# Register loops written out, and the query groups of attention 1 in four steps: an eight-layer cross-attention kernel

## The diff under test

Every register loop becomes a Python loop, so its body is written out once for each turn: in `context_prep`, `attend_turned`, `attend_heads` (SP), `attention`, `gated_mlp` and `moe_layer`. In attention 1 the four query groups of the next pair are asked for in steps 1, 5, 7 and 12, one each and always before the turn; the last group, instead of the first, waits for the output of the pair before to have left `a1m_ps_q`, and the projection waits for one query group fewer.

```diff
-            with sp.Fori(1, NP) as i:
+            for i in range(1, NP):
...
-            with pe.Fori(1, NP) as i:
+            for i in range(1, NP):
                 pair(i, False)
...
-            with eng.Fori(1, NP - 2) as i:
+            for i in range(1, NP - 2):
                 for h in range(4):
                     half(i, h)
...
-    ask_at, tail = {1: (0, 1), 5: (2,), 7: (3,)}, 4
+    ask_at, tail = {1: 0, 5: 1, 7: 2, 12: 3}, 4
...
                 n = nq * i + q
                 if up(n):
                     pe.wait_ge(q_kept, n)
-                if q == 0 and up(i - 2):
-                    pe.wait_ge(out_kept, i - 2)
+                if q == nq - 1 and up(i - 1):
+                    pe.wait_ge(out_kept, i - 1)
...
                 pe.wait_ge(o_kept, 6 * (i + 1))
-                pe.wait_ge(q_kept, nq * (min(i + 3, NP + 1) if isinstance(i, int) else i + 3))
+                pe.wait_ge(q_kept, min(nq * (i + 3) - 1, nq * (NP + 1)))
...
-                asks = ask_at.get(u, ()) if live(i, u, 0) else ()
-                for q in asks[:1]:
-                    queries(i + 1, q)
+                if live(i, u, 0) and u in ask_at:
+                    queries(i + 1, ask_at[u])
                 if live(i, u, 1):
                     turn(*((i, u - 1) if u > 0 else (i - 1, nu - 1)))
-                for q in asks[1:]:
-                    queries(i + 1, q)
-
...
                     denominator(i, u)
-                    for q in ask_at.get(u, ()):
-                        queries(i + 1, 1 - b, q)
+                    if u in ask_at:
+                        queries(i + 1, 1 - b, ask_at[u])
...
-                with eng.Fori(peel, ng - 1) as i:
+                for i in range(peel, ng - 1):
                     for u in range(nu):
                         step(i, u)
...
-                with pe.Fori(1, NC) as c:
+                for c in range(1, NC):
                     chunk(c, False)
...
-            with dve.Fori(1, NC - 1) as c:
+            for c in range(1, NC - 1):
                 chunk(c, False)
```

More of the change, by code:

```diff
@@ L205, in _ @@
             pair(0, True)
-            with dve.Fori(1, NP) as i:
+            for i in range(1, NP):
                 pair(i, False)
@@ L210, in _ @@
         def _(act):
-            with act.Fori(0, NP) as i:
+            for i in range(0, NP):
                 for h in range(2):
@@ L1470, in _ @@
                 load(0, True)
-                with sp.Fori(1, ng - 1) as i:
+                for i in range(1, ng - 1):
                     load_turned(i + 1, False)
@@ L1484, in split @@
                         low_part(pool, i, h)
-                with pool.Fori(0, ng) as i:
+                for i in range(0, ng):
                     split(i)
@@ L2148, in _ @@
                 chunk(0, True)
-                with act.Fori(1, NC) as c:
+                for c in range(1, NC):
                     chunk(c, False)
@@ L2155, in _ @@
             def _(pool):
-                with pool.Fori(0, NC) as c:
+                for c in range(0, NC):
                     for k in range(packs):
@@ L2181, in _ @@
                 chunk(0, True)
-                with dve.Fori(1, NC) as c:
+                for c in range(1, NC):
                     chunk(c, False)
```

## What the kernel has to compute

```python
x = x + _L0_xattn_ref(_layernorm(x), ctx_768, ...)
x = x + _L0_ffn_ref(_layernorm(x), ...)
x = x + _L1_xattn_ref(_layernorm(x), ctx_768, ...)
x = x + _L1_ffn_ref(_layernorm(x), ...)
x = x + _L2_xattn_ref(_layernorm(x), ctx_768, mask, ...)
x = x + _L2_ffn_ref(_layernorm(x), ...)
x = x + _L3_xattn_ref(_layernorm(x), ctx_768, ctx_768, ...)
x = x + _L3_ffn_ref(_layernorm(x), ...)

def _L1_xattn_ref(x, context, Wq, Wk, Wv, Wo, bo):
    q, k, v = x @ Wq, context @ Wk, context @ Wv        # 16 heads of 64
    attn = softmax(q k^T * SCALE)
    return (attn v) @ Wo + bo
```

## Where the time went without the edit

| | us |
|---|---|
| median of three runs | 4797.4 (4791.95 to 4810.49) |
| profiled execution | 4797.21 |
| span of its profile | 4795.5 |
| PE / PEld busy | 4123.8 (86%) / 3434.8 (72%) |
| DVE / ACT / POOL busy | 3356.7 (70%) / 2557.1 (53%) / 2123.3 (44%) |
| mean granted TensorE clock | 0.915 |

### Profiler output for the unedited kernel

One profiled execution on the slowest core, in us unless ns is written; L12 is line 12 of the kernel. 1 busy time (PEld: TensorE's weight loads), 2 busy tenths in 40 slices (PEclk: granted clock), 3 DMA queues, 4 the chain that ended last, 5 costly groups with the idle time before them and its releaser, 6 DMA issues. The chain is left out here.

```text
span 4795.5 us, 94443 instructions
## 1 busy us (share of the span) xinstructions
PE 4123.8 (86%) x31863; PEld 3434.8 (72%) x31863; DVE 3356.7 (70%) x6433; ACT 2557.1 (53%) x5650; POOL 2123.3 (44%) x2167
## 2 busy tenths in 40 slices
PE   5399999993789999999999888776999999959684
PEld 4277777773589989899898766554777777747573
DVE  4477777775567777777777688876777777745545
ACT  0056666662256666666566466663566666634341
POOL 0122222221277777777777476665122222214320
PEclk6599999996789999999999988887899999979786
DMA  7345454540101001101011000000545454400371
GB/s 248 106 106 112 103 114 101 115 88 10 30 25 30 25 25 30 30 25 30 25 30 30 19 18 18 18 1 21 113 104 114 103 115 101 109 27 0 98 183 38
DMA packets 102657, 316.15 MB, mean 66 GB/s; under 512 B 36390, under 2 KB 44888, under 8 KB 102424
## 3 DMA queue, kind: packets, MB, share of 16 engines
q1 hardware_dynamic: 98840, 294.71, 26.2%
q10 hardware_dynamic: 3584, 18.43, 1.0%
HBM read 146.07 MB, written 19.54 MB: 35 GB/s over the span
## 5 line engine op out<-in xcount | busy, mean ns | idle before, releaser
L999 POOL TENSOR_TENSOR a1m_prob<-a1m_prob,a1m_den 128x500 f32<-128x500 f32 x672 | 666.2, 1018 | 327.7 <-DVE a1m_den L1157 327.7
L1183 ACT ACTIVATE a1m_prob<-a1m_ps_s,a1m_neg_max 128x500 f32<-128x500 f32 x672 | 446.8, 674 | 518.8 <-DVE a1m_neg_max L1136 518.8
L1133 DVE TENSOR_REDUCE a1m_bank_max<-a1m_ps_s 128x1 f32<-128x500 f32 x672 | 451.9, 678 | 237.8 <-PE a1m_ps_s L1047 237.2
L715 DVE TENSOR_REDUCE a2m_bank_max<-a2m_ps_s 112x1 f32<-112x500 f32 x768 | 489.3, 669 | 151.6 <-PE a2m_ps_s L579 146.9
L715 DVE TENSOR_REDUCE a0m_bank_max<-a0m_ps_s 112x1 f32<-112x500 f32 x768 | 489.2, 669 | 150.3 <-PE a0m_ps_s L579 145.9
L1080 PE MATMUL a1m_ps_o<-a1m_prob_t,a1m_cn 125*96 125x256 f32 (+1 forms) x3456 | 502.6, 299 | 0.4 <-DVE a1m_prob_t L1145 0.4
L1080 PEld LDWEIGHTS a1m_ps_o<-a1m_prob_t,a1m_cn 125*96 125x96 f32 x3456 | 467.6, 161 | 32.9 <-issue 0.6
L798 ACT ACTIVATE a0m_prob_t<-a0m_ring 125x448 f32<-125x448 f32 x768 | 391.3, 545 | 97.0 <-PE a0m_ring L533 93.3
L798 ACT ACTIVATE a2m_prob_t<-a2m_ring 125x448 f32<-125x448 f32 x768 | 391.3, 545 | 94.3 <-PE a2m_ring L533 91.4
L1047 PE MATMUL a1m_ps_s<-a1m_cxt,a1m_qhi 96*128 96x500 f32 x1344 | 436.3, 406 | 4.2 <-POOL a1m_cxt L977 2.4
L1145 DVE TENSOR_TENSOR a1m_prob_t<-a1m_ps_t,a1m_prob_t 125x512 fp32r<-125x512 f32 x672 | 420.3, 681 | 1.5 <-ACT a1m_prob_t L1194 1.4
(11 more groups left out here) (771 smaller groups left out, 9098.7 us busy)
## 6 DMA issues: line engine op xcount, KB each, us to landing
a0m_ks<-a0m_k_hi SPq DMA_DIRECT2D x256, 187.5 KB
a2m_ks<-a2m_k_hi SPq DMA_DIRECT2D x256, 187.5 KB
a0m_ks<-a0m_k_lo SPq DMA_DIRECT2D x128, 187.5 KB
a2m_ks<-a2m_k_lo SPq DMA_DIRECT2D x128, 187.5 KB
ctx_t<-cprep_tr ACTq DMA_DIRECT2D x32, 562.5 KB
a0m_raw<-ctx_t SPq DMA_DIRECT2D x32, 562.5 KB
a1m_cxt<-ctx_t SPq DMA_DIRECT2D x32, 562.5 KB
a2m_raw<-ctx_t SPq DMA_DIRECT2D x32, 562.5 KB
```

The lines of the kernel that those rows point to most:

```text
L715: dve.tensor_reduce(bank_max[:, h % 2, u, c:c + 1], ps_s[0:ur, c, 0:BK], AX.X, ALU.max).then_inc(maxed, 1)
L999: pool.tensor_tensor(prob[:, s, at], prob[:, s, at], den[:, s:s + 1].broadcast_to([P, BK]), ALU.mult).then_inc(divided, 1)
L1133: dve.tensor_reduce(bank_max[:, s, k:k + 1], ps_s[:, k, 0:BK], AX.X, ALU.max).then_inc(bank_maxed, 1)
L1183: act.activation(prob[:, s, k * BK:(k + 1) * BK], ps_s[:, k, 0:BK], ACT.Exp, bias=neg_max[:, s:s + 1], accum_out=bank_den[:, s, k:k + 1]). ...
```

## Expected

PE was taken as the bound in the three large attentions, so only its gaps or work count. 4797.2 − 23.2 − 1.8 − 0.5 = 4771.7, with the median 0.2 higher: 4772 us; own range 4757 to 4784, with rivals 4757 to 4797.

## Measured

New time over old: 0.9946, so faster.

The changed kernel takes 4773.37 us (median of 7 runs, 4765.31 to 4778.25), before 4797.4 (7 runs, 4786.71 to 4810.49). The ratio is 0.9946, 95% interval [0.9932, 0.996]: 0.5% faster, 24 us by the medians. The profiled execution, the shortest of the seven, has a span of 4763.1 us.

What follows compares the result with a forecast made beforehand.

Steps and rivals of the forecast that it cites:

- the query slots: Attention 1: moving one query group from step 1 to 12 saves 2.15 − 0.70 = 1.45 us a pair, 23.2 for 16 pairs.
- the 0.88: Attention 1, step 1: PE's 0.88 us wait before the turn, taken as unchanged because that turn waits for VectorE's low part.
- The wait that moves to step 12: Rival, attention 1: VectorE's copies delay step 12 and step 13's maxima, up to 19.8 us given back, 4792; chance 0.09.
- Attentions 0 and 2: Written-out pair loops: 4.9 us of back edges removed, 4.9 us of late key bursts added; net 0, bounds −4.9 and +20.
- 14 hits: Attentions 0 and 2: instruction packets delaying the key burst at pair boundaries, priced 0.34 us each, 4.9 us in all.
- Code loading everywhere: Rival, attentions 0 and 2: each of 4.5 packets a pair delays a key burst, up to 120 us, 4887; chance 0.08.
- Back edges that all stall: Rival, attentions 0 and 2: every back edge stalls like the first, so 23.3 us go instead of 3.0, 4752; chance 0.04.
- Feed-forwards, context preparation, attention 3: Written-out loops there: 1.8 us saved in the feed-forwards, 0.5 in context preparation, 0 in attention 3.

Runs made afterwards that it cites:

- the loops alone: The changed kernel with the old table, order and waits of the queries in attention 1; 4795.27 us, ratio 1.0001 to the kernel before.
- The slots alone: The kernel before, its register loops kept, with the new table, order and waits of the queries in attention 1; 4774.49 us, ratio 0.9946.
- no group in step 1: The changed kernel with the first query group asked in step 3 instead of step 1; 4789.0 us, ratio 0.9968 to the kernel before.
- two groups ahead: The changed kernel with two query groups before step 1's turn, the first in the sums' tile, and none in step 12; 4768.83 us, ratio 0.9939.
- the loop put back: The changed kernel with the register loop of attentions 0 and 2 restored; 4769.95 us, ratio 0.9943 to the kernel before.
- the shift of the code: The changed kernel with 64 more matmuls at the first scores of attentions 0 and 2, shifting PE's later code by 128 instructions; 4791.23 us, one run.

## Looking back

### Why the prediction was right

The forecast was 4772 us; 4773.37 was measured. The term that carries the change, the query slots, held in mechanism and size. That the two totals lie 1.4 us apart is in part luck: the seven runs spread over 13 us, and the small terms (2.3 us) can't be told from nothing.

- **The query slots**, 23.2 us. Step 1 lost 2.15 us, step 12 got its group without a gap, and the period fell from 86.39 (the loops alone, with the old slots) to 84.94, the 1.45 that was worked out. The slots alone gave the whole ratio. That the 0.88 stays was a choice, and no group in step 1 shows the reason that was given for it: the gap grows to 1.65 us when its group is taken out.
- **The wait that moves to step 12** did not come: after the change PE has no wait in attention 1 from 1500 to 2560 us but the 0.88. Where VectorE does get two copies in one step, with two groups ahead, 0.35 us come back, and go when the second copy is moved. So that rival named a real limit, at a load that this change doesn't reach.
- **Attentions 0 and 2**, 0 net. Both ends were real: a looped pair is about 0.1 us longer, and written-out code makes key tiles late. The parts were mis-sized on both sides. Of the 4.9 us that were to go, the 1.94 of the first back edge are no steady cost of a loop, as the loop put back shows. Of the 4.9 that were to come, I took 14 hits at 0.34 us; the first profile has 8 at 0.52 on average, 4.2 together (one of them at the border to pair 15, which was written out before, too), the others 5.9 and 3.2. The price was argued from a packet that falls late in a burst; those that cost begin near its start, some 3.5 us before the scores are due. Over twelve pairs of both attentions, written out is 1.5 and 1.6 us longer in two profiles and 0.3 shorter in the third, so the zero holds only to within such sums.
- **Code loading everywhere** did not happen: 49 packets in 600 us, as the 4.5 a pair foresaw (600 / 53.4 × 4.5 = 51), and after the start of the stage only those at the beginning of a pair's first key burst were seen to cost anything.
- **Back edges that all stall** would have made the loops alone some 25 us faster. They measured 1.0001. The Trainium skill ("Runtime: NRT & Kernel Launch", section "Instruction fetch mechanics") says that a taken branch out of the current pages forces a fetch ahead of execution, so unrolling is preferred. Here the loop brought in no code after its first turn, and the measurement speaks against that rule for these loops.
- **Feed-forwards, context preparation, attention 3**, 2.3 us together, can't be shown: the loops alone moved by less than 0.11%, and single profiles of one kernel differ by 4 us in a stage. These terms are neither confirmed nor refuted.
- **The range.** Its upper end, 4784, is 2 us above what the term named for it gives (4772 + 10); nothing hangs on that.

### What to carry to other kernels

In an engine's in-order queue, look for the one step whose other work is missing, and put one piece of filler there, not two that share a buffer: the second waits for the reader of the first. A gap that another engine sets is a place where work is free, up to its width; give the second piece its own buffer and let the reader take it a step later. Writing out a long register loop is not a gain by itself: here a back edge cost about 0.1 us of a 53 us body, and the code that had to be loaded instead gave that back.

### What was not expected

- A wait of 1.65 us on PE cost more than itself in four of 15 pairs (from 1414, 1758, 2189 and 2533 us on): the granted clock in the 5.4 us behind it was 0.68 on average in each (its levels are 1.2 and 2.4 GHz), against 1.00 after the same wait in the next pair, and 1.55 us were lost. After the waits of 0.88 and 1.12 us of the kernel before, and of 0.88 of the changed one, the granted clock was 1.00 over the whole window of attention 1.
- The releaser that the profile names for a late tile ("issue", GpSimd) can be wrong where the tile's DMA is late: the landings and the instruction packets told it, and the shift of the code confirmed it.
- The granted clock at the start of a stage differs between executions of one kernel: feed-forward 2 took 160.6 or 164.4 us with no edit in between, and which pairs had a late key tile differed as well.
